# A transformer layer on one core: operand loads, first max steps and weight split put elsewhere around a block boundary

### What is the reference?

```python
q, k, v = heads(ln(x) @ Wq.T), heads(ln(x) @ Wk.T), heads(ln(x) @ Wv.T)   # 16 heads, d_k = 16
q, k = rope(q), rope(k)
scores = einsum('bhqd,bhkd->bhqk', q, k) / sqrt(16)
attn = softmax(where(causal_mask, -inf, scores))
x = x + merge(attn @ v) @ Wo.T
h = relu(ln(x) @ w1 + b1)
out = x + h @ w2 + b2
```

### What does the change do?

Max steps become functions outside the blocks, with their semaphores and the tile `part` shared by blocks 1 and 2. Block 1 ends with the first four of the 20 max steps, and block 2 begins with the fifth. Of the operand loads only those of mq and mk for the first group stay among block 1's stores; mq and mk of the second group, and aq and ak of the first, are loaded at the start of block 2. Block 2's weight split on GpSimd goes from its start into the full steps (no diagonal tile) of the last chunk of the first three iterations. At the start of block 1 the fill of ak goes from VectorE to GpSimd, the low part of the weights is made ahead of the first xt_lo, the second rstd behind both, and one Sqrt is run before the first data.

```diff
+EARLY = 4
+def max_pair(nc, pe, ops, ps, t, pair, heads=(1, 0)):
+
+    p, use = t // NS % 2, m_use(t, 2 * pair)
+    if pair == 0 and t % NS == 0:
+        pe.wait_ge(ops.m_in[p], 128 * (t // NS // 2 + 1))
...
+def max_of_pair(nc, dve, ops, ps, t, pair):
...
# block 1, SyncE
                 if left == NC:
+
                     sp.wait_ge(ops_preset, 4)
-                    for i in range(2):
-                        sp.wait_ge(qk_out[i], 32 * (NC + 1))
-                        load_m(sp, ops, qk_d, i, i)
-                if left == NC - 1:
-                    load_a(sp, ops, qk_d, 0, 0)
+                    sp.wait_ge(qk_out[0], 32 * (NC + 1))
+                    load_m(sp, ops, qk_d, 0, 0)
# block 1, TensorE
             steps(step, pe)
+
+            pe.wait_ge(xlo_done, NCHUNK)
+            pe.wait_ge(rot_read, NG * NCHUNK + NM - KD)
+            pe.wait_ge(ops.consts_done, 2)
+            for t in range(EARLY):
+                for pair in range(NP):
+                    max_pair(nc, pe, ops, ps, t, pair)
# block 1, VectorE
                 if left > 2:
                     invert_std(n + 2, p)
-                split_rot(n, 0)
-                split_rot(n, 1)
+                if left > 1:
+                    split_rot(n, 0)
+                    split_rot(n, 1)
...
+            dve.sem_inc(ops.m_read, NM)
+            nc.vector.memset(ops.part[:], -3e38).then_inc(ops.part_preset, 1)
             for n in range(2):
                 first_mean_of(n, n)
-                if n == 1:
-
-                    nc.vector.memset(ops.ak[:].bitcast(F32), float(np.full(2, SQK, np.float16).view(np.float32)[0])
-                                     ).then_inc(ops_preset, 1)
-                invert_std(n, n)
-            split_xt(0, 0)
+                if n == 0:
+                    invert_std(0, 0)
             dve.wait_ge(whi_done, 1)
             nc.vector.scalar_tensor_tensor(w_lo[:].rearrange("p k n -> p (k n)"), w_f[:].rearrange("p k n -> p (k n)"),
                                            SX, w_hi[:].rearrange("p k n -> p (k n)"), ALU.mult, ALU.subtract
                                            ).then_inc(w_done, 1)
+            split_xt(0, 0)
+            invert_std(1, 1)
             dve.wait_ge(trig_in, 32)
             steps(step, dve)
-            for g in (2, 3):
-                split_rot(NCHUNK - 1, g)
+            dve.wait_ge(ops.const_in, 48)
+            dve.wait_ge(ops.part_preset, 1)
+            for t in range(EARLY):
+                for pair in range(NP):
+                    max_of_pair(nc, dve, ops, ps, t, pair)
+                if t == 0:
+                    for g in range(NG):
+                        split_rot(NCHUNK - 1, g)
# block 1, GpSimd
+            nc.gpsimd.memset(ops.ak[:].bitcast(F32), float(np.full(2, SQK, np.float16).view(np.float32)[0])
+                             ).then_inc(ops_preset, 1)
# block 1, ScalarE
             act.wait_ge(eps_preset, 1)
+
+            nc.scalar.activation(shift[:, 1, 0:1], eps[:], ACT.Sqrt).then_inc(warmed, 1)
+            act.wait_ge(warmed, 1)
# block 2, SyncE
+            load_a(sp, ops, qk_d, 0, 0)
             load_v(0, 0)
+            store_rows(0, 0)
+            load_rows(0, 0)
+            load_m(sp, ops, qk_d, 1, 1)
             for dst, src in zip(w_f, weight_ds):
                 sp.dma_start(dst[:], src.rearrange("(k p) n -> p k n", p=P)).then_inc(w_in, 16)
-            store_rows(0, 0)
-            load_rows(0, 0)
             iteration(0, 0, first=True)
# block 2, TensorE
-            pe.wait_ge(ops.consts_done, 2)
-            for t in range(LAG):
+            for t in range(EARLY, LAG):
                 for pair in range(NP):
-                    max_pair(t, pair)
+                    max_pair(nc, pe, ops, ps, t, pair)
# block 2, GpSimd
+            def iteration(i, last=False):
+                for s in range(NS):
+                    if is_diagonal(s):
+                        mask_step(i, s)
+                    if i < len(w_f) and s == CHUNK_START[LATE]:
+                        split_weights(i)
...
```

More of the change, by code:

```diff
@@ L154, in lo_outputs, with m_use, bank_of, crosses_diagonal @@
     nc.gpsimd.tensor_tensor(ops.att_lo[:, p], ops.o_in[:, p], ops.att_hi[:, p], ALU.subtract).then_inc(ops.att_lo_done, 1)
+M_BANK, NM = 0, 4
+STEPS_M = NIT * NS
+EARLY = 4
+def m_use(t, j):
+    return G * t + j
+def bank_of(use):
+    return M_BANK + use % NM
+def crosses_diagonal(qt, kc):
+    return kc == qt // TPC
+def masked_on_pe(pair, qt, kc):
+    return pair == 0 and crosses_diagonal(qt, kc)
+def max_pair(nc, pe, ops, ps, t, pair, heads=(1, 0)):
+    p, use = t // NS % 2, m_use(t, 2 * pair)
+    if pair == 0 and t % NS == 0:
+        pe.wait_ge(ops.m_in[p], 128 * (t // NS // 2 + 1))
+    qt, kc = MAX_TILES[t % NS]
+    w = min(CH, (qt + 1) * P - kc * CH)
+    for jj in heads:
+        rows = slice(HROWS * jj, HROWS * (jj + 1))
+        pe.wait_ge(ops.m_read, use + 2 - jj)
+        masked = masked_on_pe(pair, qt, kc)
+        last = nc.tensor.matmul(ps[:, bank_of(use + jj), 0:w], ops.mq[rows, p, pair, qt * P:(qt + 1) * P],
+                                ops.mk[rows, p, pair, kc * CH:kc * CH + w], start=True, stop=not masked)
+        for part in range(2 if masked else 0):
+            n = P - HROWS * part
+            last = nc.tensor.matmul(ps[:, bank_of(use + jj), w - n:w], ops.pick[rows, part], ops.upper[rows, part, 0:n],
+                                    start=False, stop=part == 1)
+        last.then_inc(ops.m_ready, 1)
+def max_of_pair(nc, dve, ops, ps, t, pair):
+    qt, kc = MAX_TILES[t % NS]
+    use = m_use(t, 2 * pair)
+    w = min(CH, (qt + 1) * P - kc * CH)
+    if not crosses_diagonal(qt, kc) or masked_on_pe(pair, qt, kc):
+        dve.wait_ge(ops.m_ready, use + 2)
+        nc.vector.tensor_reduce(ops.part[:, qt // TPC, :, pair, qt % TPC, kc],
+                                ps[:, bank_of(use):bank_of(use) + 2, 0:w], AX.X, ALU.max).then_inc(ops.m_read, 2)
+        return
+    for jj in (1, 0):
+        bank = bank_of(use + jj)
+        dve.wait_ge(ops.m_ready, use + 2 - jj)
+        dve.sem_inc(ops.masking, 1)
+        nc.vector.tensor_tensor_reduce(
+            out=ps[:, bank, 0:w], in0=ps[:, bank, 0:w], in1=ops.mask[:, CH - w:CH], scale=1.0,
+            scalar=MASKED, op0=ALU.add, op1=ALU.max,
+            accum_out=ops.part[:, qt // TPC, jj, pair, qt % TPC, kc:kc + 1]).then_inc(ops.m_read, 1)
 class Operands:
@@ L173, in __init__ @@
         self.const_in = ctx.enter_context(nc.semaphore("const_in"))
+        self.part = ctx.enter_context(nc.sbuf_tensor("part_max", [P, NC, 2, NP, TPC, NC], F32))
+        self.part_preset = ctx.enter_context(nc.semaphore("part_preset"))
+        self.m_ready = ctx.enter_context(nc.semaphore("m_ready"))
+        self.m_read = ctx.enter_context(nc.semaphore("m_read"))
+        self.masking = ctx.enter_context(nc.semaphore("masking"))
         self.pick = ctx.enter_context(nc.sbuf_tensor("pick_sb", [P, 2, P], BF16))
@@ L242, in stage1 @@
         rhi_done, rlo_done = sem("s1_rhi_done"), sem("s1_rlo_done")
-        v_copied = sem("s1_v_copied")
+        v_copied, warmed = sem("s1_v_copied"), sem("s1_warmed")
         qk_out = [sem(f"s1_qk_out{g}") for g in range(NG)]
@@ L574, in sem @@
             return ctx.enter_context(nc.semaphore(name))
-        mask = ops.mask
+        part, m_ready, m_read = ops.part, ops.m_ready, ops.m_read
         NPROB = 3
@@ L579, in stage2 @@
         v = sb("s2_v", [P, 2, S // P, G, 2 * DK], F32)
-        part = sb("s2_part", [P, NC, 2, NP, TPC, NC], F32)
         qmax = sb("s2_qmax", [P, NC, TURN], F32)
@@ L589, in stage2 @@
         ps = ctx.enter_context(nc.psum_tensor("s2_ps", [P, 8, CH], F32))
-        M_BANK, NM, S_BANK, SB, O_BANK = 0, 4, 4, 3, 7
+        S_BANK, SB, O_BANK = 4, 3, 7
         A_DMAS = 2 * 3 * 2
-        part_preset = sem("s2_part_preset")
         v_in = [sem(f"s2_v_in{p}") for p in range(2)]
-        m_ready, m_read = sem("s2_m_ready"), sem("s2_m_read")
         qmax_preset, qmax_done, turned, nrow_done = sem("s2_qmax_preset"), sem("s2_qmax_done"), sem("s2_turned"), sem("s2_nrow_done")
         w_in, w_scaled, whi_done, w_done = sem("s2_w_in"), sem("s2_w_scaled"), sem("s2_whi_done"), sem("s2_w_done")
-        masking, selecting = sem("s2_masking"), sem("s2_selecting")
+        selecting = sem("s2_selecting")
         rows_out_done = [sem(f"s2_rows_out{c}") for c in range(NC)]
@@ L613, in stage2 @@
         ST = G * NS
-        STEPS_M = NIT * NS
         RANK = [sum(e < MAX_END[c] for e in MAX_END) for c in range(NC)]
@@ L620, in ended @@
                     if 0 <= i < NIT and t == NS * i + MAX_END[c]]
[L622 to L628, removed]
         def s_bank(s, j):
@@ L641, in prob_of @@
             return prob[:, (NS * i + s) % NPROB]
[L643 to L647, removed]
         block = ctx.enter_context(nc.Block())
@@ L743, in _ @@
         def _(pe):
[L744 to L762, removed]
             def filler_pair(p, s, pair):
```

(22 more changed lines are left out.)

### What did one profiled run look like?

The page is one execution under the profiler, slowest core; times in us unless marked ns, Lnnn a source line. Parts: engine busy times, 40 slices in busy tenths (PEclk is TensorE's granted clock), DMA queues, the critical chain, the costliest instruction groups (busy, mean ns, idle before and its releaser), DMA issues. The chain is left out here.

```text
span 2062.7 us, 54530 instructions
## 1 busy us (share of the span) xinstructions
PE 1946.8 (94%) x20128; PEld 823.0 (40%) x20128; DVE 1830.2 (89%) x3191; ACT 1514.2 (73%) x3252; POOL 622.2 (30%) x1251
## 2 busy tenths in 40 slices
PE   6886599999999999999999999999999889999998
PEld 3443133333333333333333333333323257777766
DVE  8997899999999999999999999999999067777775
ACT  6995089888898898888988889888898733333332
POOL 7998521121211212112122121221212323333331
PEclk9998599999999999999999999999999989999999
DMA  5678231330313303033030430303300212222220
GB/s 199 230 245 228 99 72 29 65 69 18 74 30 69 69 18 75 24 74 69 19 71 27 75 64 23 70 23 80 59 18 19 75 66 87 84 81 81 86 82 27
DMA packets 133607, 153.49 MB, mean 74 GB/s; under 512 B 23936, under 2 KB 99712, under 8 KB 133120
## 3 DMA queue, kind: packets, MB, share of 16 engines
q1 hardware_dynamic: 133376, 150.46, 28.0%
HBM read 90.64 MB, written 59.77 MB: 73 GB/s over the span
## 5 line engine op out<-in xcount | busy, mean ns | idle before, releaser
L933 ACT ACTIVATE s_prob<-s_ps 128x512 f32<-128x512 f32 (+3 forms) x2560 | 1198.7, 536 | 142.1 <-PE s_ps L778 113.8
L861 DVE TENSOR_REDUCE s_part<-s_ps 128x2 f32<-128x1024 f32 (+3 forms) x1024 | 1082.6, 1118 | 12.0 <-PE s_ps L755 6.4
L778 PE MATMUL s_ps<-aq,ak 64*128 64x512 f16 (+3 forms) x2560 | 759.9, 351 | 4.8 <-ACT s_prob L933 1.7
L797 PE MATMUL s_ps<-s_prob,s_v 128*32 128x256 f32 (+3 forms) x10240 | 737.7, 360 | 0.0
L755 PE MATMUL s_ps<-mk,mq 64*128 64x512 f16 (+3 forms) x2560 | 652.1, 358 | 46.5 <-DVEq L905 20.9
L963 POOL TENSOR_SCALAR_AFFINE_SELECT s_prob<-s_prob 128x128 f32<-128x128 f32 x1024 | 290.0, 292 | 1074.2 <-ACT s_prob L933 1063.6
L778 PEld LDWEIGHTS s_ps<-aq,ak 64*128 64x128 f16 x2560 | 198.2, 94 | 473.8 <-ACT s_prob L933 406.9
L797 PEld LDWEIGHTS s_ps<-s_prob,s_v 128*32 128x32 f32 x10240 | 201.8, 108 | 383.0 <-issue 220.7
L868 DVE CUSTOM_DVE_ANT_0 s_ps<-s_ps,mask_sb 128x512 f32<-128x512 f32 (+3 forms) x512 | 241.7, 511 | 17.4 <-PE s_ps L755 16.9
L755 PEld LDWEIGHTS s_ps<-mk,mq 64*128 64x128 f16 x2560 | 156.8, 93 | 122.8 <-DVE s_part L861 85.3
L1231 ACT ACTIVATE s_h_f<-s_ps,s_b_s 128x512 f32<-128x512 f32 x128 | 88.0, 687 | 107.0 <-PE s_ps L1096 86.0
(11 more groups left out here) (102 smaller groups left out, 1759.2 us busy)
## 6 DMA issues: line engine op xcount, KB each, us to landing
v_scratch<-s_vst SPq DMA_DIRECT2D x32, 512.0 KB, 3.9
s_v<-v_scratch SPq DMA_DIRECT2D x16, 1024.0 KB, 11.9
att_scratch<-s_o SPq DMA_DIRECT2D x64, 256.0 KB, 2.5
aq<-qk_scratch SPq DMA_DIRECT2D x96, 128.0 KB, 4.4
ak<-qk_scratch SPq DMA_DIRECT2D x96, 128.0 KB, 7.0
s_xin<-x SPq DMA_DIRECT2D x16, 512.0 KB, 4.2
qk_scratch<-s_r_lo SPq DMA_DIRECT2D x64, 128.0 KB, 2.3
qk_scratch<-s_r_hi SPq DMA_DIRECT2D x64, 128.0 KB, 2.4
```

What stands on the lines that cost most here:

```text
L778: nc.tensor.matmul(ps[:, s_bank(s, j), q0:CH], ak[rows, p, j // 2, kb * P:(kb + 1) * P], aq[rows, p, j // 2, c * CH + q0:(c + 1) * CH], st ...
L797: last = nc.tensor.matmul(ps[32 * j:32 * j + 32, O_BANK, cols], v[:, p, kb, j, :], prob_of(i, s)[:, j, cols], start=kb == 0 and part == 0, ...
L861: nc.vector.tensor_reduce(part[:, qt // TPC, :, pair, qt % TPC, kc], ps[:, bank_of(use):bank_of(use) + 2, 0:w], AX.X, ALU.max).then_inc(m_ ...
L933: nc.scalar.activation(prob_of(i, s)[:, j, q0:CH], ps[:, s_bank(s, j), q0:CH], ACT.Exp, scale=1.0 / (SQK * DK ** 0.5)).then_inc(p_done, 1)
```

### What were the times without the change?

| what | value |
|---|---|
| median of three runs | 2066.78 us |
| the profiled execution | 2064.47 us, its span 2062.7 us |
| busy share of the span | TensorE 94%, VectorE 89%, ScalarE 73%, GpSimd 30% |
| 20 to 120 us (block 1) | VectorE busy 95.60 of 100 us, GpSimd 91.11, ScalarE 85.50, TensorE 85.04; granted clock 1.00 |
| 200 to 240 us (around the boundary) | VectorE busy 29.76 of 40 us, TensorE 16.12, ScalarE 3.55; granted clock 0.50 |
| 240 to 280 us | TensorE busy 34.10 of 40 us, VectorE 36.93; granted clock 0.68 |
| 280 to 320 us | TensorE busy 39.65 of 40 us; granted clock 1.00 |
| weight split of block 3's weights (L978 to L982) | on GpSimd, from 225.5 to 251.8 us |

### What was expected?

Waits, not an engine's work, were taken to set the first block's tail and second's head, with a nearly full TensorE behind. 2.5 + 7 + 7 = 16.5 us off 2066.8 gave 2050.5 us, range 2044 to 2059.

### Faster or slower?

The kernel needs nearly the same time, 0.31% less.

| | before | changed |
|---|---|---|
| median | 2066.33 us (20 runs, 2060.81 to 2076.45) | 2059.58 us (20 runs, 2056.66 to 2070.02) |
| ratio | | 0.9969, 95% interval 0.9956 to 0.9982 |
| profiled execution, its span | 2064.47 us, 2062.7 us | 2068.45 us, 2066.7 us |

The change makes the kernel 0.3% faster, about 6.4 us by the ratio, where 16.5 us were forecast. The changed kernel was profiled once more beside the experiments (2058.91 us, span 2057.2 us), and where spans are compared, this second profile is used.

What follows compares the result with a forecast made beforehand.

Steps and rivals of the forecast that it cites:

- First chain: Start of block 1: ak's fill on GpSimd and weights split first start the projection about 2.9 us earlier; 2.5 us kept.
- Tail of block 1: End of block 1: with operand loads moved, cast, split and last stores follow GpSimd's last rotation; boundary about 205, 7 us earlier.
- Early max steps: Block boundary: first four max steps fill TensorE's 20.9 us idle hole; 8.2 us less about 1 to start, so 7 us.
- The low clock after the boundary: Stretch of 200 to 280 us: TensorE's low clock probably stays, since VectorE paces the max steps.
- The head in sum: First block's tail and second's head, first chain included: 2.5 + 7 + 7 = 16.5 us off 2066.8.
- the nearly full TensorE behind it: Everything behind the block boundary: TensorE is nearly full, so time won earlier should move the end by the same amount.
- The failed step: Block 2's full steps: the weight split moved there, where GpSimd has no masks to make, should cost nothing.
- The strongest way to the other side: Full score steps: GpSimd's 26 us weight splitting holds VectorE, and with it TensorE, for all its length, giving 2076 us.

### Why was the prediction wrong?

The main cause of the outcome: the change wins 15.6 us by the start of the attention block (block 2) and gives 10.1 us back at two places, near 380 and 471 us, because the moved weight split makes VectorE wait. The changed kernel was profiled twice, first in an execution of 2068.45 us, then in one of 2058.91. The net of the profile of before and this second one is 5.5 us (spans 2062.7 and 2057.2 us), and the timed ratio, 0.9969, says 6.4 us. With the split held back by one step of the attention, about 2.6 us, the whole 15.7 us are still there in the last iteration, and the median is 2052.13 us, with ratio 0.9911; moving the split alone in the kernel before costs 10 us in the trace and makes it slower, ratio 1.0036.

- First chain (filling ak on GpSimd and splitting the weights first; forecast 2.5 us off; right). The first projection starts at 16.47 us, not 19.21, and in the second profile of the changed kernel the last rotation of block 1 on VectorE ends 2.8 us earlier. In the first profile only 0.9 us of this is left: 1.8 us were lost by 34.34 us, most of them where one VectorE op took 1.71 us beside GpSimd, not 0.66.
- Tail of block 1 (loads moved from among the last stores; forecast 7 us; a little high). ScalarE no longer waits 11.5 us for stores. Block 2 begins at 204.19 us in the second profile instead of 212.25, which is 8.1 us, 2.8 of them from the first chain; so the tail itself gave 5.3 us. The boundary forecast at about 205 us came true, but the sum counted its 7 us and the first chain's 2.5 us beside each other, and a boundary at 205 us holds both.
- Early max steps (the first four of them done in block 1; forecast 7 us; right). From the start of block 2 to its first full max reduction 8.16 us passed before, and 0.85 us now: 7.3 us. The low clock after the boundary stayed, as was said.
- The head in sum: 2.8 + 5.3 + 7.3 = 15.4 us, measured at the first score as 253.67 - 238.31 = 15.4, of 16.5 forecast. The lead also carries through the nearly full TensorE behind it, as forecast, where nothing holds VectorE: with the split held back by one step, the median of four runs is 2068.19 - 2052.13 = 16.1 us below that of the kernel before in the same session.
- The failed step: "The weight split goes into full steps, where GpSimd has no masks to make, and should cost nothing." The sum looked only at GpSimd's own queue there. At the very boundary where the split starts, VectorE writes the negated row maxima (nrow), a 0.18 us TENSOR_SCALAR from SBUF to SBUF. Beside GpSimd's 5.37 us scaling of 2048 columns it took 5.03 us, TensorE stood 3.81 us meanwhile, and its clock was at half for 3.4 to 6.8 us around the end of this. Each large weight cost 4.1 to 4.5 us at once and 0.2 to 0.8 us more in the steps right behind, while the clock was still at half; together the two make 9.5 us in one profile and 10.1 in the other.
- The strongest way to the other side named the right pair of engines and the wrong size: it let GpSimd hold VectorE for all 26 us of the split and came to 2076 us. The reductions from PSUM, which are nearly all that VectorE does there, are not held (1.14 us each beside the split and alone), nor is the transpose right ahead of nrow, which also goes from SBUF to SBUF (0.21 us, as elsewhere). Only the nrow write is, for what remains of the one GpSimd op that it meets.

The trace of before had shown the pattern at its start, and it was passed over: while GpSimd filled mk with a 3.51 us op, VectorE's negation of four means, 4 columns wide, took 2.43 us and ended with the fill (timeline of the kernel before; start, duration):

```profile
5.99 3.51 POOL L458 MEMSET mk<- 128x4096 f32 x1
...
7.09 2.43 DVE L380 TENSOR_SCALAR s_negmean<-s_mv 128x4 f32<-128x4 f32 x1
```

In the changed kernel the two rows stand beside each other in the same way, and this op takes 2.41 us:

```profile
5.99 3.51 POOL L540 MEMSET mk<- 128x4096 f32 x1
...
7.11 2.41 DVE L455 TENSOR_SCALAR s_negmean<-s_mv 128x4 f32<-128x4 f32 x1
```

In the kernel before, the split ran from 225.5 to 251.8 us, and the next nrow came at 254.83: no collision, so its old place was harmless by 3 us. By the Trainium skill, page "SBUF — State Buffer", section "Who interferes with whom", VectorE and GpSimd share one pair of SBUF ports under an exclusive lock, which whichever issues first holds for its whole instruction; of VectorE's ops, TENSOR_SCALAR is one that can ask for the pair, and on this chip a reduction never does. The 5.03 us beside 5.37 us agree with it, and so do the reductions from PSUM, which ran at their usual 1.14 us. The nrow write beside a scaling of 512 columns (0.27 us) does not, as told below.

The spread within each kernel comes in part from the end of block 2, where the max steps have run out. The clock falls to half there in every profile, but for very different lengths. It was 3.4 us before and in the second profile of the changed kernel, and 33.3 us passed in both between the last two copies of the output; it was 30.7 us in the first profile, and 43.5 us passed. With the split held back by one step it was 23.9 us, and of the lead of 15.71 us at the last copy but one 8.02 us were left at the last. Why the length differs was not tested, and nothing of it is laid to the change.

### What carries over to other kernels?

- Before moving work of GpSimd beside VectorE, look at which VectorE ops stand in the new place, however short; a 0.18 us op held for 5 us costs what its followers cost. Held here were a TENSOR_SCALAR from SBUF to SBUF (5.03 us, not 0.18) and a TENSOR_TENSOR with both inputs in SBUF (1.71 us, not 0.66). Not held were reductions from PSUM (1.14 us each) and a transpose from SBUF to SBUF (0.21 us).
- If the two must overlap, start GpSimd's long op after the short VectorE op (one constant wait did it), or cut it into pieces. Pieces of 512 columns freed nrow here (0.27 us); that is no rule for every op, as the next section shows.
- When a lead is won early in a long pipeline, compare the same instruction's start in both traces all along it; the place where the lead falls says where to look for the cause.

### What was not expected of the hardware?

For this pair of ops, whether VectorE's is held depends on the width of GpSimd's, not only on which began first. Beside a scaling of 2048 columns, begun 0.37 us before it, nrow took 5.03 us. Beside one of 512 columns (the small weight, iteration 0), begun 0.38 us before it and lasting 1.50 us, it took 0.27 us, 0.09 more than its usual 0.18; these two lines are from GpSimd's and VectorE's timelines of the changed kernel:

```profile
294.49 1.50 POOL L999 TENSOR_SCALAR s_w_f<-s_w_f 128x512 f32<-128x512 f32 x1
...
294.87 0.27 DVE L917 TENSOR_SCALAR s_nrow<-s_qmax_t 128x32 f16<-128x32 f32 x1
```

The same 0.27 us appeared beside the large weight once that was cut to pieces of 512 columns. The runs show the difference, not its reason.

A GpSimd op of 512 columns can still hold VectorE. In block 1, where GpSimd multiplies by the sine and adds, 16 of VectorE's 64 writes of r_lo (two inputs in SBUF) took 1.71 to 1.76 us in the changed kernel's first profile, and most of the others 0.68. This is the first of them; in the second profile the same write took 0.66 us:

```profile
32.59 1.27 POOL L558 TENSOR_TENSOR s_rot_b<-s_rot_b,s_sin 128x512 f32<-128x512 f32 x1 [2.56 <-DVE s_rot_b L483]
...
32.70 1.71 DVE L488 TENSOR_TENSOR s_r_lo<-s_rot_a,s_r_hi 128x512 f16<-128x512 f32 x1 [0.19 <-ACT s_r_hi L604]
```
